# A 2-layer graph network with experts on one core: two one-hot buffers instead of eight in the census, a table copy moved, and node groups started six turns later

### What is the reference?

```python
def _rgcn_layer(x, edge_index, edge_type, edge_attr, basis, att, root, bias):
    weight = jnp.einsum('rb,bio->rio', att, basis)          # 16 relations from 8 bases
    H = jnp.einsum('ni,rio->nro', x, weight)
    # a loop edge of the last relation is appended for every node
    msg = H[src, et] * ea[:, None]
    summ = jax.ops.segment_sum(msg, dst, num_segments=n)
    cnt = jax.ops.segment_sum(jnp.ones_like(ea), dst, num_segments=n)
    return summ / cnt[:, None] + x @ root + bias

# x: 6250 x 256; 100,000 edges; the layer runs twice
h = layernorm(x)
h = relu(layer_norm(h + _rgcn_layer(h, ...layer 1...)))
h = relu(layer_norm(h + _rgcn_layer(h, ...layer 2...)))
x = x + h
# then: attention over 131,072 other edges gives gates, 4 experts (256 -> 512 -> 256), top 2, residual
x = x + experts(layernorm(x), gates)
```

### What was edited?

It does three things in the prelude and layer 0. The census has two one-hot buffers instead of eight, and TensorE counts the matrix of slot m two slots later, after the matmuls of slot m + 2; VectorE writes matrix m only when matrix m - 2 has been counted. The copy of x to `x_pad` is issued in layer 0, behind its weight loads on the same queue, and waited for at the end of layer 0. The first node group of layer 0 starts at slot 70 instead of 64, and the steps that finish the census come a few slots later.

```diff
@@ constants
-PACE, CENSUS = SLOTS // NT, 64
+PACE, CENSUS = SLOTS // NT, 70
@@ prelude, sync
-                        e.dma_start(x_pad[0:N, :], a["x"]).then_inc(x_copied, 16)
                         e.wait_ge(h_kept, 16 * LOADS)
-                        e.wait_ge(x_copied, 16)
@@ layer, buffers
-                    one = [sums[0][:, :, :, :].rearrange("p c b w -> p (c b w)")[:, j * 2 * P:(j + 1) * 2 * P].bitcast(BF16).rearrange("p (s w) -> p s w", w=WS) for j in range(8)]
+                    one = [sums[0][:, j, 0:2, :].rearrange("p b w -> p (b w)").bitcast(BF16).rearrange("p (s w) -> p s w", w=WS) for j in range(2)]
@@ layer, vector: one_hot(m)
-                            if m >= 8:
-                                e.wait_ge(c_used, m - 7)
-                            v.tensor_tensor(one[m % 8][:, :, :], rel_t[:, 16 * m:16 * m + n].unsqueeze(2).to_broadcast([P, n, WS]),
+                            if m >= 2:
+                                e.wait_ge(c_used, m - 1)
+                            v.tensor_tensor(one[m % 2][:, :, :], rel_t[:, 16 * m:16 * m + n].unsqueeze(2).to_broadcast([P, n, WS]),
                                             iota_row[:, 0:WS].unsqueeze(1).to_broadcast([P, n, WS]), ALU.is_equal).then_inc(c_made, 1)
@@ layer, vector: slot loop, l == 0
                                 if s < CHUNKS:
                                     one_hot(s)
-                                if s == CHUNKS + 7:
+                                if s == CHUNKS + 3:
                                     take_counts()
-                                if s == CHUNKS + 11:
+                                if s == CHUNKS + 10:
                                     spread_counts()
-                                if s == CHUNKS + 16:
+                                if s == CHUNKS + 18:
                                     invert()
@@ layer, tensor: count(m)
-                                t = nc.tensor.matmul(psC[:, 4 * m + i:4 * m + i + 1], one[m % 8][:, 4 * i:4 * i + 4, :].rearrange("p s w -> p (s w)"), ones_b[:, :],
+                                t = nc.tensor.matmul(psC[:, 4 * m + i:4 * m + i + 1], one[m % 2][:, 4 * i:4 * i + 4, :].rearrange("p s w -> p (s w)"), ones_b[:, :],
                                                      start=True, stop=True)
@@ layer, tensor: slot loop, behind the slot's matmuls, l == 0
-                                if s < CHUNKS:
-                                    count(s)
-                                if s == CHUNKS + 3:
+                                if 2 <= s < CHUNKS + 2:
+                                    count(s - 2)
+                                if s == CHUNKS + 5:
                                     turn_counts()
-                                if s == CHUNKS + 8:
+                                if s == CHUNKS + 12:
                                     sum_counts()
@@ layer, sync, l == 0
+                            e.dma_start(x_pad[0:N, :], a["x"]).then_inc(padded, 16)
                             e.wait_ge(zero_set, 2)
                             e.dma_start(x_pad[N:NP, :], zeros[0:NP - N, :]).then_inc(padded, 16)
@@ end of layer 0, sync
-                            e.wait_ge(padded, 16)
+                            e.wait_ge(padded, 32)
```

More of the change, by code:

```diff
@@ L174, in prelude @@
                 ps = [sc.enter_context(nc.psum_tensor(f"p_ps{q}", [P, 512], F32)) for q in range(8)]
-                (padded, made, blocks_in, first_in, x_set, x_copied, att_in, step, row_of, rows_in, grouped, summed, spread_out, got_kn, turned,
+                (padded, made, blocks_in, first_in, x_set, att_in, step, row_of, rows_in, grouped, summed, spread_out, got_kn, turned,
                  rooted, typed, mixed, h_kept) = (
-                    sem(f"p_{n}") for n in ("padded", "made", "blocks_in", "first_in", "x_set", "x_copied", "att_in", "step", "row_of",
+                    sem(f"p_{n}") for n in ("padded", "made", "blocks_in", "first_in", "x_set", "att_in", "step", "row_of",
                                             "rows_in", "grouped", "summed", "spread_out", "got_kn", "turned", "rooted", "typed", "mixed", "h_kept"))
```

### What does the profiler show before the change?

The page is one execution under the profiler, slowest core; times in us unless marked ns, Lnnn a source line. Parts: engine busy times, 40 slices in busy tenths (PEclk is TensorE's granted clock), DMA queues, the critical chain, the costliest instruction groups (busy, mean ns, idle before and its releaser), DMA issues. The chain is left out here.

```text
span 4657.8 us, 63528 instructions
## 1 busy us (share of the span) xinstructions
PE 3688.3 (79%) x17474; PEld 3019.9 (65%) x17474; DVE 2259.8 (49%) x5524; ACT 763.8 (16%) x1361; POOL 3277.3 (70%) x3276
## 2 busy tenths in 40 slices
PE   3799999999998899999999998588899999200100
PEld 2678888888887688888888887366677677200100
DVE  6855455454553556665656555465500522212346
ACT  0122222111100222221111000122222333100000
POOL 2577777777775777777777775577777777777530
PEclk8999999999999999999999999799999999655555
DMA  6366665555543666665655554411212222111227
GB/s 205 114 202 211 211 203 195 191 182 175 183 154 122 204 207 212 206 205 188 198 188 177 168 161 130 105 31 31 42 41 45 80 60 68 40 17 23 68 94 248
DMA packets 286832, 649.99 MB, mean 140 GB/s; under 512 B 80083, under 2 KB 176116, under 8 KB 261277
## 3 DMA queue, kind: packets, MB, share of 16 engines
q0 software_dynamic: 131024, 271.43, 21.7%
q1 hardware_dynamic: 124625, 238.11, 15.6%
q10 hardware_dynamic: 30860, 136.47, 7.5%
HBM read 467.45 MB, written 186.31 MB: 140 GB/s over the span
## 5 line engine op out<-in xcount | busy, mean ns | idle before, releaser
L925 POOL DMA_INDIRECT e_got<-h_d,src_t x1960 | 1982.7, 1012 | 596.9 <-issue 432.2
L1016 PE MATMUL e_psA<-e_by_node,e_got 128*128 128x256 f32 x7840 | 1768.2, 382 | 67.0 <-SPq L1113 61.3
L1016 PEld LDWEIGHTS e_psA<-e_by_node,e_got 128*128 128x128 f32 x7840 | 1478.2, 191 | 272.1 <-issue 85.6
L1383 POOL DMA_INDIRECT rec<-gat_table,srt x1024 | 1053.3, 1029 | 344.6 <-issue 311.8
L875 DVE SCALAR_TENSOR_TENSOR e_by_node<-iota_row,rel_t,coef 128x256 f32<-128x256 f32 x1960 | 900.1, 482 | 346.7 <-PE e_psA L1016 333.6
L985 PE MATMUL e_psX<-basis,e_sums 128*128 128x256 f32 x3136 | 697.5, 381 | 16.2 <-DMA e_sums<-sums_d 16.2
L985 PEld LDWEIGHTS e_psX<-basis,e_sums 128*128 128x128 f32 x3136 | 600.5, 192 | 139.2 <-issue 45.8
L1052 ACT ACTIVATE e_stage<-e_psA 128x512 f32<-128x512 f32 x392 | 234.0, 597 | 2238.6 <-PE e_psA L1016 2238.6
L813 DVE TENSOR_TENSOR e_rooted_rows<-e_psX,e_bias 128x256 f32<-128x256 f32 x98 | 41.6, 425 | 797.6 <-PE e_psX L985 797.6
L1461 PE MATMUL f_psU<-f_xT,f_w 128*128 128x256 f32 (+1 forms) x1600 | 391.2, 391 | 47.1 <-ACT f_xT L1501 46.7
L1476 PE MATMUL f_psY<-f_w,f_hid 128*128 128x256 f32 x1568 | 391.0, 393 | 0.0
(11 more groups left out here) (352 smaller groups left out, 2299.4 us busy)
## 6 DMA issues: line engine op xcount, KB each, us to landing
sums_d<-e_stage ACTq DMA_DIRECT2D x98, 1024.0 KB
e_sums<-sums_d SPq DMA_DIRECT2D x98, 1024.0 KB, 6.3
e_got<-h_d,src_t POOLq DMA_INDIRECT x1960, 2.9
o_y<-y_d SPq DMA_DIRECT2D x49, 512.0 KB, 4.0
y_d<-f_y ACTq DMA_DIRECT2D x24, 1024.0 KB
rec<-gat_table,srt POOLq DMA_INDIRECT x1024, 2.4
e_own<-h_d SPq DMA_DIRECT2D x98, 128.0 KB
run_d<-rec SPq DMA_DIRECT2D x16, 768.0 KB
```

What stands on the lines that cost most here:

```text
L925: e.indirect_dma_start(out=got[:, j, :], out_offset=None, in_=h_d[l][:, :], in_offset=bass.IndirectOffsetOnAxis(ap=src_t[:, s:s + 1], axis ...
L1016: m = nc.tensor.matmul(psA[:, bass.ds(places[s % 4] + c * (CELL // 2), CELL // 2)], got[:, j, c * P:(c + 1) * P], by_node[s % MADE][:, :, ...
L1383: e.indirect_dma_start(out=rec[:, n, 0:REC], out_offset=None, in_=gat_table[:, :], in_offset=bass.IndirectOffsetOnAxis(ap=srt[:, n, 0:1], ...
```

### How fast was the old version?

| what | value |
|---|---|
| median of 3 runs | 4667.77 us (4659.72 to 4673.6) |
| the profiled execution | 4659.72 us, its span 4657.8 us |
| TensorE / VectorE / GpSimd busy, share of the span | 79% / 49% / 70% |
| last vector operation of the prelude (L352) starts | 154.86 us |
| first matmuls of layer 0 (L1016, four records, 2.07 us long, granted clock 0.50) start | 171.15 us |
| TensorE in 210 to 215 and 215 to 220 us | busy 2.77 and 2.41 of 5 us, granted clock 1.00 in both |
| TensorE in 258 to 263 us | granted clock 0.66 |
| `mix_last`'s chain on VectorE (L752), from 180.60 us | 5.48 us |

### What happened to the run time?

Change in run time: +2.8%.

The changed kernel takes 4791.82 us (median of 4 runs, 4790.39 to 4799.09) against 4664.67 us for the kernel before (4659.72 to 4673.6): a ratio of 1.0277, with a 95% interval of 1.0265 to 1.029. That is 127 us slower. The profiled execution of the changed kernel took 4803.05 us, above its median, and that of the kernel before was the fastest of its set, so their spans lie 143 us apart; the medians carry the verdict.

What follows compares the result with a forecast made beforehand. The prediction took TensorE as the limit of layer 0 after the census. About 70 us for alternation and exposed vector work, plus 8 (clock), minus 4 (ring), plus 3, gave 77 us: 4,745 us, range 4,705 to 4,800.

Steps and rivals of the forecast that it cites:

- That TensorE's lost time in the census moves everything behind it: Layer 0 after the census: TensorE is the limit, so whatever it loses in the first 64 slots delays everything behind.
- the strongest case for no loss: Behind the census: gathers set the pace, so the delay is caught up, near 4,665 us; chance of same time 0.05.
- That the change closes a loop: Census: VectorE loses its lead of up to eight slots and alternates with TensorE, 0.92 us more a slot, 57 us.
- The length of a slot at full clock: Census slot: 1.20 us matmuls and counts, 0.65 us one-hot to `by_node`, then 0.48 us, 2.33 us against 1.41 us.
- The work of VectorE that had been hidden: Census: operations of `mix_last` and the sort, some 13 us, hidden under VectorE's lead before, now stand in the chain.
- The clock, forecast as 8 us: Census: idle TensorE may get half the clock, its leg growing about 0.9 us a slot; 8 us added, an estimate.
- A full gather ring afterwards: Layer 0 after the census: the gather ring is full and gives back some 4 us.
- The copy and the later groups: Prelude saves nothing; copy competes with layer 0's first gathers, up to 5 us; groups from slot 70 only move work.

### Why was the prediction right in its direction and its loop, and too small by the clock?

The measured outcome is 127 us slower, 4791.82 us against 4664.67 us. Its cause is that VectorE and TensorE alternate in the 64 slots of the census instead of working side by side, with TensorE's granted clock at 0.50 while they do: the alternation is worth some 79 us of it and the clock some 50 us. With eight one-hot buffers again the kernel took 4666.83 us, and with two buffers but each matrix counted in its own slot 4667.67 us; with the copy and the first group put back, and only the buffers and the late count changed, it took 4792.37 us. With the change kept whole and TensorE's gaps filled with matmuls of zeros, whose results nobody uses, it took 4743.03 us, and the granted clock was 0.93 to 0.97 in the census.

**That TensorE's lost time in the census moves everything behind it.** Right. The census, from first to last count, grew from 89.0 to 224.7 us, 135.7 us, and from 500 to 1000 us TensorE is busy for 500.00 of 500 us in both kernels. So the gathers did not turn out to be the limit behind the census, which was the strongest case for no loss.

**That the change closes a loop.** Right. One-hot matrix m waits for the count of matrix m - 2, which the diff puts behind the matmuls of slot m, and these wait for `by_node` m, which VectorE makes just before matrix m. It takes both parts of the change: with two buffers and no lag the kernel lost 0.11% (0.01% to 0.2%), with the lag and eight buffers 0.17% (0.07% to 0.26%). A lead of eight slots is thus more than the census needs.

**The length of a slot at full clock, forecast as 2.33 us.** Slightly short: it is 2.47 us. The forecast added lengths of rows: 1.20 us of TensorE, 0.65 us to the start of `by_node`, 0.48 us of `by_node`. In the loop the legs are 1.24, 0.61 and 0.61 us: from the start of `by_node` to the first matmul it is 0.61 us, since the matmuls start 0.13 us behind the end of a 0.48 us instruction. Over 62 slots the difference is some 9 us.

**The work of VectorE that had been hidden, forecast as 13 us.** Of the right size: 63 slots at 3.42 us are 215.5 us, and the counts took 224.7 us, so some 9 us are left for `mix_last` (a chain of VectorE operations that runs once) and the sort. The longest wait of TensorE, 7.6 us where a usual one is 1.26 us, is `mix_last`'s.

**The clock, forecast as 8 us: the step that failed.** The forecast named the half clock, but gave it 8 us; the argument was that from 210 to 220 us of the kernel before TensorE was about half busy and still granted 1.00. But in the changed kernel the clock is 0.50 in every stretch of 50 us from 200 to 400 us. It costs 3.42 - 2.47 = 0.95 us a slot, which is 59 us over 62 slots, and with the gaps filled the kernel was some 50 us faster. The size of the leg at half clock was forecast well (0.9 us more); how many slots would run so was not. Ten microseconds at full clock in one place were taken for the rule of a phase of two hundred.

**A full gather ring afterwards, forecast to give back 4 us.** About right: in the 238 us behind the last counts TensorE is busy for 234.90 us in the kernel before (262 to 500 us) and for 237.87 us in the changed one (403 to 641 us), which is 3 us. That it is the full ring which gives them back is likely, but no run shows it alone.

**The copy and the later groups.** Right that neither matters much. With eight buffers again, and both of them and the late count kept, the kernel lost 0.17%; with the alternation in place, putting both back gave nothing that shows. The last vector operation of the prelude starts at 154.97 us, against 154.86 us before, so taking the copy out of the prelude saved nothing. The first matmuls of layer 0 started 1.8 us later, at 172.91 us. The copy is issued 4 us ahead of them, and the traces, one for each kernel, tell its part: just before them TensorE is idle for 13.13 and 13.62 us in the two traces with the copy in the prelude, and for 14.37 to 14.84 us in the four with the copy in layer 0. So the copy in layer 0 goes with some 1.3 us, the difference of the two means, where 3 us were forecast.

In sum, the forecast of 77 us was made of some 69 us for all but the clock, where the filled gaps measured some 79 us (70 to 87 us by the interval), and 8 us for the clock, where they measured some 50 us. The time came out inside the range, near its upper end: the range had room for a clock term six times as large as the forecast's, but its working did not lead there.

The clock was half by the profile's own rows, without a stall longer than 7.6 us and mostly with gaps of 1.26 us. The Trainium skill says in "TensorE: Matmul & The Clock Gate", section "What's actually happening", that "the default state is throttled, and activity releases the throttle"; the trace agrees behind the census, where TensorE is full again and is granted 1.00; in the census TensorE worked, with its gaps, and the clock still stayed at 0.50. The same page, section "A second HAM failure mode: psum-queue depth-cycling", tells of a kernel whose frequent short idle gaps between groups of matmuls made the clock swing between its two states. Here it did not swing: it stayed at 0.50 for all of 182 to 400 us.

### What carries over to other kernels?

When buffers are cut or a consumer is put later, write out the loop: which write waits for which read, and which instruction of the same slot stands ahead of that read in its engine's order. Where the consumer lags by as many turns as there are buffers, and waits behind work that needs the same turn of the producer, the lead is zero; here two buffers read in their own slot cost 0.11%, eight buffers read two slots late 0.17%, and two buffers read two slots late 2.8%. A loop that leaves TensorE idle about half the time has to be priced at both clocks, and where the phase is long, the half clock belongs in the likeliest case.

### What did the runs show of the hardware that was not expected?

With 3.42 us a slot, of which TensorE waits 1.26 us, the granted clock stayed at 0.50, though TensorE was busy for 60% of the time (130.30 of 218 us):

```profile
182.00:400.00 218.00, 130.30 (x483) 92.72 (x484) 77.85 (x146) 23.98 (x40) 82.36 (x61) 0.50 0.25 80
```

It had been 0.53 from 172 to 179 us, where TensorE started with 5.5 us of matmuls without a gap, and 0.99 from 179 to 182 us; the matmuls at 182.21 us, behind two waits of 1.26 us, were at 0.50 again. So it fell without any longer gap since it had risen. In the kernel with matmuls on a zero matrix in each gap, and the same waits otherwise, it was 0.93 to 0.97, and the slot 2.47 us. So matmuls of zeros whose results nobody reads made a kernel some 50 us faster than it was without them. In the kernel before, 2.77 and 2.41 busy us of 5 had gone with a clock of 1.00 between 210 and 220 us, and 4.68 busy us of 5 with 0.66 between 258 and 263 us: the busy share of a short stretch does not foretell the clock.
